# Inputs laid out for their tiles, x pieces by truncation, and five buffers of converted counts in a four-layer graph network

**Profile.** One profiled execution on the slowest core, in us unless ns is written; L12 is line 12 of the kernel. 1 busy time (PEld: TensorE's weight loads), 2 busy tenths in 40 slices (PEclk: granted clock), 3 DMA queues, 4 the chain that ended last, 5 costly groups with the idle time before them and its releaser, 6 DMA issues.

```text
span 2326.6 us, 49102 instructions
## 1 busy us (share of the span) xinstructions
PE 1708.7 (73%) x12351; PEld 1347.8 (58%) x12352; DVE 1482.6 (64%) x3954; ACT 978.5 (42%) x2475; POOL 1491.1 (64%) x1503
## 2 busy tenths in 40 slices
PE   4666666666666666666898888888888885289696
PEld 3555554554444544545676767676766775267575
DVE  7555555555555555556677777777777776746456
ACT  4555555555555555552222222222222223354343
POOL 6777777777777777773777777777777771311010
PEclk9888898988889888896899999999999995599798
DMA  5222222222222222221233333333333320000000
GB/s 120 79 79 77 78 76 77 76 78 76 76 77 78 76 76 77 77 78 25 59 65 63 64 63 63 64 62 64 63 66 62 65 57 11 23 6 11 12 11 17
DMA packets 208346, 141.31 MB, mean 61 GB/s; under 512 B 129566, under 2 KB 184994, under 8 KB 208315
## 3 DMA queue, kind: packets, MB, share of 16 engines
q0 software_dynamic: 58016, 103.25, 18.5%
q1 hardware_dynamic: 149615, 36.49, 7.3%
q10 hardware_dynamic: 684, 1.20, 0.2%
HBM read 132.58 MB, written 8.25 MB: 61 GB/s over the span
## 4 chain that ended last, share of the span: by engine, by line
POOL 33%; issue 27%; DVE 15%; PE 12%; DMA 7%; ACT 4%; DVEq 2%; POOLq 0%; ACTq 0%; PEldq 0%; PEld 0%; SPq 0%
POOL early L454 21%; POOL turns L454 10%; PE p L996 6%; DMA turns<-table_msg,idx 4%; DVE late L1544 3%; DMA early<-table_x,idx 3%; DVE shared L1533 2%; PE p L857 2%; ACT turns L578 1%; ACT turns L537 1%; PE p L940 1%; DVE turns L1550 1%; PE p L838 1%; DVE shared L1657 1%; DVE early L1568 1%
## 5 line engine op out<-in xcount | busy, mean ns | idle before, releaser
L454 POOL DMA_INDIRECT early<-table_x,idx x784 | 762.1, 972 | 244.5 <-issue 237.5
L454 POOL DMA_INDIRECT turns<-table_msg,idx x637 | 618.5, 971 | 195.8 <-issue 185.2
L857 PE MATMUL p<-turns,early 128*128 128x200 bf16 x2352 | 279.6, 278 | 277.2 <-DMA early<-table_x,idx 277.2
L940 PE MATMUL p<-acc,late 125*128 125x240 bf16 x3675 | 443.2, 280 | 19.3 <-DVE turns L1553 19.2
L857 PEld LDWEIGHTS p<-turns,early 128*128 128x128 bf16 x2352 | 220.0, 108 | 340.0 <-DMA early<-table_x,idx 333.3
L940 PEld LDWEIGHTS p<-acc,late 125*128 125x128 bf16 x3675 | 373.5, 103 | 61.1 <-issue 28.9
L1544 DVE TENSOR_SCALAR late<-srow,nodes 125x384 bf16<-125x384 f16 x1225 | 316.9, 327 | 44.3 <-issue 40.2
L1427 DVE TENSOR_TENSOR counts<-counts,p 125x625 f32 x196 | 157.8, 805 | 290.8 <-PE p L857 287.0
L849 PE MATMUL p<-late 128*125 128x500 bf16 x784 | 297.7, 458 | 58.8 <-issue 35.9
L1407 DVE TENSOR_SCALAR late<-iota,turns 128x626 bf16<-128x626 f16 x784 | 264.1, 400 | 115.0 <-issue 64.4
L537 ACT ACTIVATE turns<-p 128x200 f32<-128x200 f32 (+3 forms) x401 | 124.2, 311 | 446.6 <-PE p L857 425.3
(11 more groups left out here) (192 smaller groups left out, 2171.3 us busy)
## 6 DMA issues: line engine op xcount, KB each, us to landing
early<-table_x,idx POOLq DMA_INDIRECT x784
turns<-in_edge_attr SPq DMA_DIRECT2D x195, 64.0 KB
turns<-in_src SPq DMA_DIRECT2D x49, 224.0 KB
turns<-table_msg,idx POOLq DMA_INDIRECT x637
table_x<-late SPq DMA_DIRECT2D x5, 420.0 KB
table_att<-shared SPq DMA_DIRECT2D x5, 288.8 KB
x<-in_x SPq DMA_DIRECT2D x1, 1400.0 KB
table_sum<-shared SPq DMA_DIRECT2D x5, 280.0 KB
```

Of the source, the lines that this page charges most:

```text
L454: pool.indirect_dma_start(rows[:, b, k, 0:TABW[l]] if l > 0 else xrows[:, b, k, :, :].rearrange("p m f -> p (m f)"), None, tables[l].ap(), ...
L857: last = pe.matmul(to, xrows[:, b, k, m, :], kinds[:, k, :], start=(k == 0 and m == 0), stop=(k == T - 1 and m == 2))
L940: last = pe.matmul(picked[t], srchot[:, w, t, :], ypieces[:, w, :], start=(w == 0), stop=(w == NW - 1))
```

**Timings so far.**

- median of the runs: 2330.36 us
- the profiled execution / its span: 2328.47 us / 2326.6 us
- TensorE busy: 1708.7 us (73%)
- VectorE busy: 1482.6 us (64%)
- ScalarE busy: 978.5 us (42%)
- GpSimd busy: 1491.1 us (64%)
- HBM read / written: 132.58 MB / 8.25 MB

**Task.**

```python
# 0: relational: out = relu(segment_sum((x @ weight[type])[src], dst) + x @ self_loop + bias)
# 1: messages, hidden width 80
h = leaky_relu(concat([x[src], edge_attr]) @ W1.T, 0.01)
mean = segment_sum(h, dst) / maximum(degree, 1)
out = leaky_relu(concat([x, mean]) @ W2.T + b2, 0.01)
# 2: attention, 4 heads of 32, with self loops
h = x @ W.T; hl = leaky_relu(h, 0.2)
e = exp(s_src(hl)[src] + s_dst(hl)[dst])
out = segment_sum(h[src] * e / (segment_sum(e, dst)[dst] + 1e-9), dst) + bias
# 3: sum
agg = segment_sum(x[src], dst)
p = relu(concat([x, agg]) @ W + b); out = p / maximum(norm(p), 1e-12)
```

**Modification.** The arrays are permuted, transposed and padded outside the chip: x by windows and also transposed, the indices by partition and group, the edge features transposed per group, and all weights as the matmuls take them. The transposes and copies that did this on the chip are gone. The bf16 pieces of x are no longer rounded values but the upper halves of the f32 words (`upper`), and x is loaded in five chunks. The zeroing of `counts` moves from GpSimd to ScalarE, in six parts, with a seventh on VectorE. The self products of layer 0 are seven matmuls on the transposed x, ahead of the first group. Converted counts have five buffers in place of three, the window sums have three banks in one layer and five in the other in place of two, ScalarE converts two chunks ahead, and layer 2's two products per window are one matmul of 256 columns.

```diff
-POOL_ZEROS = NI * AB * 4 // 5 // 4 * 4
+ZEROS = (0, 6000, 7600, 9200, 10800, 12400, 14000)
+CUTS = tuple(range(0, N, 500)) + (N,)
...
-READ = (2, 1, 3, 4, 5)
-FREED = (1, 2, 4, 5, 3)
+READ = {2: (4, 5, 3, 6, 7), 3: (1, 2, 3, 4, 5)}
...
+        cbf += [carve(buf, SB, at, VW * WIN, BF16).rearrange("p (h d) -> p h d", h=VW)
+                for buf, at in ((early, NW * 3 * TABW[3] * 2), (indices, 0))]
+        cbf_slot = [0, 1, 3, 4, 2]
...
+        def upper(t):
+            return t.bitcast(BF16).rearrange("p j (f two) -> p j f two", two=2)[:, :, :, 1]
+        banks = ps("banks", [P, 8, 512])
+        p0, p1, p2, p3 = [banks[:, 2 * n:2 * n + 2, :] for n in range(4)]
...
-        dense_bank = [p2[0:WIN, j % 2, :] for j in range(CH)]
-        self_bank = [p1, p3, p2, p1, p2]
+        dense_bank = {l: [banks[0:WIN, n, :] for n in which] for l, which in ((2, (5, 6, 7, 5, 6)), (3, (5, 6, 7, 2, 3)))}
+        both = banks[0:WIN, 2:5, :].rearrange("p a n -> p (a n)")[:, 0:CH * 2 * F].rearrange(
+            "p (j a f) -> p j a f", j=CH, a=2)
+        self_banks = [p1[:, 0, :], p1[:, 1, :], p3[:, 0, :], p3[:, 1, :]]
...
+            for c in range(NC):
+                sp.dma_start(xfull[:, c * CH:(c + 1) * CH, :], x_in[:, c * CH:(c + 1) * CH, :]).then_inc(s_x_in[c], 16)
+            sp.dma_start(w0[:, :, :], W0).then_inc(s_w_in, 16)
...
-                sp.wait_ge(s_piece[2], c + 1)
+                sp.wait_ge(s_piece, 2 * c + 2)
+                sp.wait_ge(s_xrest[1], c + 1)
...
+            sp.dma_start(xt[:, :], xt_in).then_inc(s_xt_in, 16)
...
-            pool.memset(counts[:, 0:POOL_ZEROS].bitcast(I32), 0).then_inc(s_zeroed, 1)
...
             def first_remainder(c):
-                pool.wait_ge(s_piece[0], c + 1)
+                pool.wait_ge(s_x_in[c], 16)
                 if c > 1:
-                    pool.wait_ge(s_piece[2], c - 1)
+                    pool.wait_ge(s_piece, 2 * (c - 2) + 2)
+                    pool.wait_ge(s_xrest[1], c - 1)
                 ws = slice(c * CH, (c + 1) * CH)
-                pool.tensor_tensor(xleft[c % 2], x[:, ws, :], xpieces[:, ws, 0, :], ALU.subtract).then_inc(s_xrest[0], 1)
+                pool.tensor_tensor(xleft[c % 2], x[:, ws, :], upper(x[:, ws, :]), ALU.subtract).then_inc(s_xrest[0], 1)
             def second_remainder(c):
-                pool.wait_ge(s_piece[1], c + 1)
-                pool.tensor_tensor(xleft[c % 2], xleft[c % 2], xpieces[:, c * CH:(c + 1) * CH, 1, :], ALU.subtract
+                pool.wait_ge(s_xrest[0], c + 1)
+                pool.tensor_tensor(xpieces[:, c * CH:(c + 1) * CH, 2, :], xleft[c % 2], upper(xleft[c % 2]), ALU.subtract
                                    ).then_inc(s_xrest[1], 1)
             first_remainder(0)
...
-                        hold(pool, "pool", s_dense[l], c * CH + FREED[j])
+                        hold(pool, "pool", s_dense[l], c * CH + (j + 1))
                         pool.tensor_copy(cbf[cbf_slot[j]], cnt[:, :, bass.ds(c * (CH * WIN) + j * WIN, WIN)]
                                          ).then_inc(s_pcbf[l], 1)
...
-                        edge_features(i, b)
...
+            act.dma_start(dst_by_group[:, :, :], dst_rows).then_inc(s_idx_in[0], 16)
+            act.dma_start(raw[:, 0, :, :], dst_pgk).then_inc(s_idx_in[1], 16)
+            act.dma_start(srcT[:, :, :], src_pgk).then_inc(s_idx_in[2], 16)
+            act.dma_start(raw[:, 1, :, :], etype_pgk).then_inc(s_idx_in[3], 16)
...
+            def zero_counts(n):
+                cells = counts[:, 4 * ZEROS[n]:4 * ZEROS[n + 1]].bitcast(F32)
+                to_sbuf(cells, kcode[:, 0:1].to_broadcast([P, ZEROS[n + 1] - ZEROS[n]])).then_inc(s_zeroed, 1)
+            zero_counts(0)
+            for c in range(NC):
                 ws = slice(c * CH, (c + 1) * CH)
-                if m > 0:
-                    act.wait_ge(s_xrest[m - 1], c + 1)
-                to_sbuf(xpieces[:, ws, m, :], x[:, ws, :] if m == 0 else xleft[c % 2]).then_inc(s_piece[m], 1)
-            def chunk_transposed(c):
-                act.wait_ge(s_xtp[0], c + 1)
-                if c > 1:
-                    act.wait_ge(s_prod[0], c - 1)
-                to_sbuf((xT, sT)[c % 2][:, :, 0:WIN],
-                        flat(p0).rearrange("p (j n) -> p j n", n=P)[:, 0:CH, 0:WIN]).then_inc(s_xts[0], 1)
-            def from_bank(to, bank):
-                for h in range(2):
-                    to_sbuf(to[:, h * HG:(h + 1) * HG, :].rearrange("p g k -> p k g"),
-                            bank[:, h, 0:T * HG].rearrange("p (k g) -> p k g", k=T)).then_inc(s_banks, 1)
-            act.wait_ge(s_tr, 1)
-            from_bank(srcT, p3)
-            from_bank(par[:, 1, :, :], p3)
-            act.wait_ge(s_tr, 2)
-            from_bank(dstT, p2)
-            act.wait_ge(s_tr, 3)
-            from_bank(par[:, 2, :, :], p1)
-            act.wait_ge(s_x_in, TURN)
-            x_piece(0, 0)
-            for c in range(NC):
-                if c < NC - 1:
-                    x_piece(0, c + 1)
-                x_piece(1, c)
-                if c > 0:
-                    x_piece(2, c - 1)
-                    chunk_transposed(c - 1)
-            x_piece(2, NC - 1)
-            chunk_transposed(NC - 1)
+                act.wait_ge(s_x_in[c], 16)
+                to_sbuf(xpieces[:, ws, 0, :], upper(x[:, ws, :])).then_inc(s_piece, 1)
+                act.wait_ge(s_xrest[0], c + 1)
+                to_sbuf(xpieces[:, ws, 1, :], upper(xleft[c % 2])).then_inc(s_piece, 1)
+                zero_counts(c + 1)
+            act.wait_ge(s_xrest[1], NC)
             relation_pass()
...
-                hold(act, "act", s_dense[l], c * CH + FREED[j])
+                hold(act, "act", s_dense[l], c * CH + (j + 1))
...
-                for j in between[0:4 if n < 4 else 2]:
-                    counts_to_bf16(n - 1, c + 1, j)
+                for j in between[0:2]:
+                    counts_to_bf16(n - 1, c + 2, j)
                 roots = 2 if n == 4 else 1
                 if n == 4:
                     act.wait_ge(s_var[n], c * 2 + 1)
                     act.activation(small[:, 5, 0:CH], small[:, 4, 0:CH], ACT.Sqrt).then_inc(s_root[n], 1)
-                    for j in between[2:4]:
-                        counts_to_bf16(n - 1, c + 1, j)
+                    for j in between[2:3]:
+                        counts_to_bf16(n - 1, c + 2, j)
...
+                    else:
+                        act.wait_ge(s_prod[n], c + 2)
+                        frm = both[:, :, 1, :]
                     to_sbuf(tabs[:, :, 0:TABW[n]], frm).then_inc(s_tab[n], 1)
+                for j in between[2 if n < 4 else 3:4]:
+                    counts_to_bf16(n - 1, c + 2, j)
...
-                        for j in ACTS:
-                            counts_to_bf16(n - 1, 0, j)
-                        with act.Fori(0, NC - 1) as c:
+                        for c in range(2):
+                            for j in ACTS:
+                                counts_to_bf16(n - 1, c, j)
+                        with act.Fori(0, NC - 2) as c:
                             node_chunk(n, c, ACTS)
+                        node_chunk(n, NC - 2)
                         node_chunk(n, NC - 1)
...
-            def transpose_edges(i, b):
+            def edge_products(i, b):
                 pe.wait_ge(s_eas[b], i * 16 + 16)
-                pe.transpose(p1[:, b % 2, T * HID:T * HID + P], eas[:, b, :], ident[:, :]).then_inc(s_etp, 1)
-            def edge_products(i, b):
-                pe.wait_ge(s_ets, i * SLOTS + (b + 1))
-                pe.matmul(p1[:, b % 2, 0:T * HID], eaT[:, b % 2, :],
+                pe.matmul(p1[:, b % 2, 0:T * HID], eas[:, b, :],
...
+                pe.wait_ge(s_w_in, 16 * 13)
+                pe.wait_ge(s_xt_in, 16)
+                for n, (lo, hi) in enumerate(zip(CUTS, CUTS[1:])):
+                    bank = self_banks[n % len(self_banks)]
+                    if n >= len(self_banks):
+                        pe.wait_ge(s_prod_read[0], n + 1 - len(self_banks))
+                    pe.matmul(bank[:, 0:hi - lo], wself[:, :], xt[:, lo:hi], start=True, stop=True).then_inc(s_prod[0], 1)
+                pe.wait_ge(s_prod_read[0], len(CUTS) - 1)
                 group(0, 0)
...
-                pe.wait_ge(s_dread[l], c * CH + READ[j])
+                pe.wait_ge(s_dread[l], c * CH + READ[l][j])
                 for h in range(VW):
-                    last = pe.matmul(dense_bank[j][:, 0:wide], cbf[cbf_slot[j]][:, h, :],
+                    last = pe.matmul(dense_bank[l][j][:, 0:wide], cbf[cbf_slot[j]][:, h, :],
                                      parts[l][:, h, 0:wide], start=(h == 0), stop=(h == VW - 1))
...
-            transpose_indices(1, 1, p3)
-            transpose_indices(2, 0, p2)
-            transpose_indices(3, 2, p1)
-            pe.wait_ge(s_x_in, TURN)
-            transpose_chunk(0)
+            pe.wait_ge(s_const, 8)
             spread_reaches()
-            pe.wait_ge(s_w0_in, 16 * 2)
```

(147 more changed lines are left out.)

109 lines of the change are left out of this document (23 added, 86 removed).

**Outcome.** New time over old: 0.9924, so faster.

The changed kernel takes 2311.79 us (median of 4 runs, 2310.3 to 2313.72) against 2329.19 us for the kernel before in the same comparison: a ratio of 0.9924, 95% interval 0.9912 to 0.9937. It is 17.4 us faster, where 34 us were forecast. The profiled execution has a span of 2309.8 us, 16.8 us less than before.

The account below looks back on a forecast made before the run. It took GpSimd's issuing of gathers to bound the two long passes, with TensorE working through windows of counts in the dense stages. Sum: 2330.4 - 15 - 1 - 10 - 8 = 2296 us, range 2284 to 2309.

Parts of the forecast that it names:

- The start: Before the first gather: pieces need x alone, first gather near 33 us, 17 to 18 us earlier; net -15 us.
- given back: First layer's start: first group waits for self products, all four slots may fill, returning about 3 us of the gain.
- The two long passes: GpSimd's 784 and 637 gathers: cost per gather stays, edge transposes and copies leave TensorE and ScalarE; -1 us.
- The fourth layer: Dense stage: five buffers and five banks remove nearly all 2.27 us of waits per chunk, five times; -10 us.
- The third layer: Dense stage: TensorE idles 2.4 us per chunk, of which three banks recover part; -8 us.
- a third bank: Third layer's window sums: three banks recover perhaps 1.5 us per chunk, and 2 us in the first chunk.
- the wider products: Dense stages: they stream as many columns and save nearly nothing.

**Why the prediction was wrong.**

The direction was right, the size was not: 2296 us were forecast and 2311.8 us measured. Four steps, taken one by one:

**The start, forecast at -15 us, was near in its sum by luck, as two errors cancel.** The first gather was expected at 33 us and came at 26.29 us (50.47 before); 3 us were expected to be given back and 7.4 us were. The last piece of x was expected near 27 us and was ready at 21.8 us: ScalarE began its zeroing at 4.64 us, since the loads it issues are fewer and its table load came at 3.11 us instead of 6.50, and a chunk's copies and zeroing took 2.67 us instead of about 3. The store then took 4.5 us instead of 6. What was given back is waiting: the first group's matmuls start at 42.75 us (57.07 before), behind the self products (from 31.49 us, when the transposed x has landed) and VectorE's additions of them. The prediction had GpSimd wait only when 16 gathers had filled the four slots; it waited 1.48 us before the ninth and 3.75 us before the thirteenth, for indices that ScalarE had yet to write. With the first gather held back by 7.8 us the thirteenth came 1.9 us later and the kernel took 2313.8 us instead of 2311.8. So -24.2 + 7.4 = -16.8 us, to some 1 to 2 us: in runs whose start is the same the last gather of the first layer came between 1031.1 and 1033.9 us.

**The two long passes, forecast at -1 us, gained nothing.** The first holds the 7.4 us above; the second took 0.8 us more from its first gather to its last (813.0 against 812.2 us). Its gathers took 971 ns on average before and after, with some 300 ns between two, and the transposes and copies taken off TensorE and ScalarE changed nothing there.

**The fourth layer, forecast at -10 us, was right: -11.6 us.** TensorE waited 1.62 us per chunk for a converted buffer and 0.65 us for a bank. After, its 625 matmuls run in 103.28 us without a gap. No run tells apart what the five buffers, the five banks and ScalarE's lead of two chunks did.

**The third layer, forecast at -8 us, is the step that failed: it lost 10.7 us (157.4 to 168.1 us).** The prediction took 1.5 of TensorE's 2.4 idle us per chunk, and 2 us in the first chunk, as time that a third bank would give back, and put the wider products at nearly nothing. The first chunk gained 0.7 us (41.2 to 40.5 us from the first conversion to the chunk's transposes), the others lost. Both terms overlook that a chunk there is a loop: transposes, one window of matmuls, the products, VectorE's steps, and again the transposes. Its 26.95 us were still 27.1 us with five buffers and two or three banks, once the products were narrow again and no window ran at a lower clock, and TensorE's idle time is only what the loop leaves. The main cause of the loss is that the wide product, as it was built in, lengthens this loop. ScalarE can copy the table rows out only after the whole product, and VectorE waits for that copy before its addition, about 0.8 us. This delay puts VectorE's cast just behind the start of GpSimd's conversion of a window of counts, which holds it until its own end: 3.02 us instead of 0.56. With the two narrow sets of products back, and VectorE's addition ahead of its wait for the copy, the cast took 0.56 us, the stretch 160.7 us and the kernel 2304.6 us. With the wide product kept and GpSimd's conversion given to ScalarE, 159.7 us and 2302.8 us. With both edits, 151.3 us and 2295.3 us. No run kept the wide product with the addition ahead of the wait. The addition needs the product alone, so, as an estimate from the timeline, the whole 0.8 us could be had back that way; whether the width or the order of the wait is to blame stays open.

The remaining 3.2 us are the third bank's, by the profiled stretches. It lets TensorE run ahead through its windows, so that its idle time gathers in one long wait ahead of the transposes. In the changed kernel, for one, it idled 3.77 us before the transposes, the granted clock of the window behind them was 0.65, that is a mix of the levels 1.2 and 2.4 GHz, and the window took 6.63 us instead of 4.37. With narrow products and two banks, idle pieces of 1.80 and 1.13 us, the clock was 1.00, the stretch 157.4 us, as before the change, and the kernel took 2301.4 us; its runs overlap with those of the kernel with three banks (2300.92 to 2307.04 us), so that the 3.2 us rest on the traces. In the changed kernel's own trace windows at a lower clock make up about 4.5 of the 10.7 us: 2.8 us in the chunk of the 3.77 us wait, its transposes included, and 1.7 us in the next.

So the measured gain of 17.4 us (16.8 in the profiled executions) is an earlier start (-16.8, read at the last gather of the first layer) and a fourth layer without waits (-11.6), less what the wide product and the third bank cost in the third layer (+10.7; 7.5 and 3.2 by the two runs that take them out in turn), and 0.8 us in the stretches between.

The Trainium skill, "SBUF — State Buffer", section "Who interferes with whom", says that VectorE in its two-port modes, or with two inputs from SBUF against a GpSimd instruction that reads SBUF, shares a port pair with GpSimd, and that whoever starts first keeps it for the whole instruction while the other fully blocks. The traces agree: in the changed kernel the cast that started 0.18 us after GpSimd's conversion took 3.02 us, and in the kernel before the conversion that started 0.10 us after a subtraction of VectorE with two inputs from SBUF (0.82 us) took 3.38 us instead of 2.79. The cast has one input; no view shows the mode that it ran in. The same section says that a reduction never contends on trn2; the reduction that lies within this conversion of the kernel before, at 2089.99 us, took its usual 0.57 us.

**What to carry to other kernels.**

Before buffers or banks are added for an engine that idles, follow the chain of one period. Here it closed through other engines: more buffers and banks brought nothing in the third layer, and a shorter loop did (25.5 us per chunk instead of 26.95). Merging two sets of products can lengthen such a loop where someone was waiting for the first alone; see then that no one waits for more than it needs. With VectorE and GpSimd both on SBUF, a delay of under 1 us can move a 0.6 us operation behind a 2.8 us one, so look at durations line by line and not at busy shares. When the first wait of a long pipeline is removed, look for the next one at once: here 24 us of head start were worth about 17.

**What the runs showed of the hardware that was not expected.**

Even the smallest operations of VectorE pay for an overlap with GpSimd: at the start a step on 98 by 2 numbers takes 0.17 us alone (10.73 us) and 1.17 to 1.23 us beside GpSimd's subtractions (from 11.34 us), seven times between 11.3 and 20.3 us, about 7 us of VectorE's index arithmetic. In this trace they can cost little: the self products, for which the first group waits too, start only when the transposed x has landed, at 31.49 us.

How idle time is cut matters for TensorE's clock. In the third layer of the kernel before, the changed kernel and five variants of it, TensorE waited ahead of a chunk's transposes with a window behind them 28 times. After the 16 waits of 1.85 us or less that window took 4.4 us. After the 12 waits of 2.36 to 3.77 us it took 5.28 to 6.81 us eight times (5.40 after 2.44, 6.04 after 3.15 and 6.63 after 3.77 us, for three) and 4.4 us four times (after 2.38, 3.07, 3.69 and 3.70 us), so the wait ahead of it alone doesn't decide. Two executions of the same third layer differ in this: 6.63, 6.04 and 4.4 us in one, 6.81, 4.4 and 5.61 us in the other.
